# Gated cross-attention on eight cores: sigmoids ahead of squares on ScalarE, and a fused last scaling

**Profiler page.** How to read it: one execution, slowest core, us unless ns; L and a number is a source line. 1 busy time by engine, 2 the same in 40 slices (tenths; PEclk the granted TensorE clock), 3 DMA queues, 4 the chain that set the end, 5 groups by cost and what they waited for, 6 DMA issues and landing times.

```text
span 153.6 us, 1726 instructions; the slowest of 8 cores (149.7 to 153.6 us)
## 1 busy us (share of the span) xinstructions
PE 137.0 (89%) x684; PEld 116.5 (76%) x684; DVE 105.7 (69%) x115; ACT 73.6 (48%) x101; POOL 6.2 (4%) x19
## 2 busy tenths in 40 slices
PE   0099999999999999999999999999999999999600
PEld 0077888888998898888888888888888888888600
DVE  0185835349946773699357899952887995899671
ACT  3154731389809443505684861802974013443640
POOL 1000000000000000000000000000000000042060
PEclk9999999999999999999999999999999999999965
DMA  4899999999993000000000000000693000006115
GB/s 69 250 275 340 352 340 313 356 274 285 335 339 166 0 0 2 0 4 2 0 0 0 0 0 4 0 0 0 181 379 123 4 0 0 0 0 223 50 68 205
DMA packets 4759, 18.97 MB, mean 124 GB/s; under 512 B 528, under 2 KB 656, under 8 KB 3728
## 3 DMA queue, kind: packets, MB, share of 16 engines
q1 hardware_dynamic: 4464, 18.29, 36.5%
q10 hardware_dynamic: 288, 0.59, 1.4%
HBM read 16.78 MB, written 2.10 MB: 123 GB/s over the span
## 4 chain that ended last, share of the span: by engine, by line
PE 80%; DVE 6%; DMA 4%; ACT 3%; issue 1%; POOL 1%; POOLq 1%; DVEq 0%
PE psum L665 75%; PE psum L720 5%; DMA wt_raw<-in_wt 4%; DVE row L569 2%; DVE P L563 2%; ACT P L392 1%; ACT P L387 1%; DVE row L574 1%; POOLq L43 1%; PE psum L750 1%; POOL stat L248 1%; ACT G L392 0%; DVE G L563 0%; DVE P L583 0%; DVEq L43 0%
## 5 line engine op out<-in xcount | busy, mean ns | idle before, releaser
L665 PE MATMUL psum<-g_h,a_h 128*128 128x512 f32 x64 | 25.3, 395 | 0.0
L665 PE MATMUL psum<-g_h,a_l 128*128 128x512 f32 x64 | 25.0, 390 | 0.0
L665 PE MATMUL psum<-g_l,a_h 128*128 128x512 f32 x64 | 24.9, 389 | 0.0
L665 PE MATMUL psum<-wt_h,ct_h 128*128 128x512 f32 x32 | 13.1, 453 | 7.6 <-DVE wt_h L434 7.6
L665 PEld LDWEIGHTS psum<-g_h,a_l 128*128 128x128 f32 x64 | 12.0, 188 | 2.6
L665 PEld LDWEIGHTS psum<-wt_h,ct_h 128*128 128x128 f32 x32 | 7.0, 222 | 9.1 <-ACT ct_h L260 7.5
L665 PEld LDWEIGHTS psum<-g_h,a_h 128*128 128x128 f32 x64 | 12.0, 188 | 2.4
L665 PEld LDWEIGHTS psum<-g_l,a_h 128*128 128x128 f32 x64 | 12.0, 188 | 2.3
L665 PE MATMUL psum<-wt_h,ct_l 128*128 128x512 f32 x32 | 12.5, 432 | 0.0
L260 ACT ACTIVATE T_h<-T_raw 128x2048 fp32r<-128x2048 f32 x4 | 7.6, 1921 | 10.2 <-PE psum L665 10.2
L429 DVE TENSOR_TENSOR g_l<-g_raw,g_h 128x2048 fp32r<-128x2048 f32 x4 | 9.1, 2287 | 4.3 <-ACT g_h L260 4.3
(11 more groups left out here) (109 smaller groups left out, 299.0 us busy)
## 6 DMA issues: line engine op xcount, KB each, us to landing
g_raw<-in_g SPq DMA_DIRECT2D x4, 1024.0 KB, 20.0
B_raw<-in_g SPq DMA_DIRECT2D x3, 1024.0 KB, 10.4
a_raw<-in_xt SPq DMA_DIRECT2D x4, 512.0 KB, 15.2
row<-in_x SPq DMA_DIRECT2D x4, 512.0 KB, 6.8
wt_raw<-in_wt SPq DMA_DIRECT2D x3, 512.0 KB, 10.1
ct_raw<-in_ct SPq DMA_DIRECT2D x4, 256.0 KB, 7.3
T_raw<-in_g SPq DMA_DIRECT2D x1, 1024.0 KB, 13.8
out<-row SPq DMA_DIRECT2D x2, 512.0 KB, 3.0
```

The costliest lines, as they stand in the source:

```text
L665: return nc.tensor.matmul(tile, a, m, start=start, stop=stop, skip_group_check=True)
```

**Starting point.**

- median of 3 runs: 155.52 us (155.25 to 173.69)
- the profiled execution's own time: 155.31 us
- its span, slowest core: 153.6 us
- spans of the 8 cores: 149.7 to 153.6 us
- busy, TensorE / VectorE / ScalarE / GpSimd: 137.0 / 105.7 / 73.6 / 6.2 us
- TensorE's share of the chain that ended last: 80%

**Task.**

```python
memory_proj = einsum('bme,de->bmd', memory, W_mem)
scores = einsum('bnd,bmd->bnm', x, memory_proj) / sqrt(D)        # D = 1024
memory_context = einsum('bnm,bmd->bnd', softmax(scores), memory_proj)
gate = sigmoid(einsum('bnf,df->bnd', concatenate([x, memory_context]), W_gate) + b_gate)
fused = x + gate * memory_context
out = fused * rsqrt(mean(square(fused)) + 1e-6) * norm_w
```

**Change tried.** ScalarE takes the sigmoid of unit 5 ahead of the square of unit 4, and the sigmoid of unit 6 ahead of the square of unit 5. The first half of row tile 1 was weighted by `norm_w` in one VectorE instruction and then scaled in another up to column 384, with ScalarE scaling from 384 on; now one VectorE instruction does both for columns 0 to 511, and ScalarE scales 512 to 1023. The stores follow the same cut.

```diff
-        SPLIT = 384
@@ sync
             sp.wait_ge(scaled, 3)
-            sp.dma_start(out[:, 1, :SPLIT], row[:, 1, :SPLIT]).then_inc(out_done, DMA)
+            sp.dma_start(out[:, 1, HALF[0]], row[:, 1, HALF[0]]).then_inc(out_done, DMA)
@@ scalar
             for i in range(2):
                 act.wait_ge(product_mm, product_done("M3", i))
                 sigmoid(4 + i, bank(U_BANK[i]))
-                square(4 + i)
+            square(4)
             act.wait_ge(product_mm, product_done("M2", 0))
             sigmoid(6, bank(C11_BANK[0]))
+            square(5)
             act.wait_ge(product_mm, product_done("M2", 1))
             sigmoid(7, psum[:, C11_BANK[1], 0:256])
             square(6)
...
-            act.wait_ge(weighted, 3)
+            act.wait_ge(weighted, 2)
             act.wait_ge(rstd_done, NT)
-            nc.scalar.activation(row[:, 1, SPLIT:], row[:, 1, SPLIT:], ACT.Copy, scale=rstd[:, 1:2]
+            nc.scalar.activation(row[:, 1, HALF[1]], row[:, 1, HALF[1]], ACT.Copy, scale=rstd[:, 1:2]
                                  ).then_inc(act_scaled, 1)
             act.wait_ge(act_scaled, 2)
-            act.dma_start(out[:, 1, SPLIT:], row[:, 1, SPLIT:]).then_inc(out_done, DMA)
+            act.dma_start(out[:, 1, HALF[1]], row[:, 1, HALF[1]]).then_inc(out_done, DMA)
@@ vector
             dve.wait_ge(last_done, 1)
-            weigh(1, HALF[0])
-            dve.wait_ge(weighted, 3)
-            dve.wait_ge(rstd_done, NT)
-            nc.vector.tensor_scalar(row[:, 1, :SPLIT], row[:, 1, :SPLIT], rstd[:, 1:2], None, ALU.mult
-                                    ).then_inc(scaled, 1)
+            scale(1, NT, HALF[0])
             scale(0, 3, HALF[0])
```

**After the run.** Run time went down by 0.92%.

The changed kernel takes 153.7 us (median of 22 runs) against 155.29 us for the kernel before; the ratio is 0.9908, with a 95% interval of 0.989 to 0.9926. The ratio is worked out over the 42 executions in the fast state (one of 22 was slow for either kernel) and not from the two medians, which differ by 1.6 us; it means about 1.4 us less.

The account below looks back on a forecast made before the run. The prediction took TensorE to set the pace up to about 139 us, then a tail shared by ScalarE, VectorE and GpSimd. Sum: 155.5 - 1.2 (order) + 0.25 (tail) = 154.6 us, range 154.1 to 155.3.

Parts of the forecast that it names:

- The forecast of the swap: ScalarE's order at the last product's first half: sigmoid ahead of the waiting square keeps 1.2 of VectorE's 1.27 us idle.
- the last 256 columns: End of TensorE's last product: they leave TensorE near 144.6 us, early enough not to hold the steps moved forward.
- taking it out frees nothing on the path: Tail: the separate VectorE weighting only filled the wait for GpSimd's power, so removing it gains 0 us.
- The longer fused scaling: Tail, VectorE behind GpSimd's power: scaling grows from 0.42 us to about 0.74, about 0.25 us more in step time.
- The forecast's tail: Work after the last reduction: removed weighting frees nothing, longer scaling delays row 0's half and output transfers, 0.25 us lost.
- The two terms: ScalarE's new order, 1.2 us gained, and the tail with its longer scaling, 0.25 us lost.

**Why the prediction had the direction right and the gain too small.**

**The main cause.** The kernel became faster by 0.92% (ratio 0.9908) chiefly because one sigmoid on ScalarE no longer stands behind a square that itself waits for VectorE. Before, TensorE finished the first half of its last product at 141.74 us, and ScalarE took its sigmoid only at 142.99; VectorE idled for 1.27 us. With this one swap alone, the kernel took 154.04 us (ratio 0.9917), and from the end of that half to the start of VectorE's last reduction it was 4.5 us in place of 5.7. That stretch is the same with the whole change. The rest, 0.17 us, comes from the tail behind it.

**The forecast of the swap held.** It said that with the sigmoid ahead of that square 1.2 of the 1.27 us would be kept. The traces show 5.72 - 4.53 = 1.19 us, and 1.18 to 1.20 over all cores. The square that had been in front moved behind the sigmoid at no price, as said, and the last 256 columns did not hold the chain up. One statement beside it was off without a price: the forecast let TensorE set the pace up to about 139 us, where the chain that ended last in the kernel before had left TensorE at 130.87 us.

**The step that failed: "taking it out frees nothing on the path".** The forecast read the weighting, a VectorE multiplication of the last row's first half by `norm_w` of 0.69 us, as filler in the time in which VectorE waits for GpSimd's power, and left the power's 1.05 us as it was. But the weighting lengthened the very wait that it filled. It started at 147.99 us and the power at 148.04. Without the weighting the power takes 0.55 us on all cores, and the last scaling starts 0.65 us after the power's start in place of 1.16. With an unneeded VectorE multiplication of the same size put in its place in the changed kernel, both inputs in SBUF, the power took 1.05 us again, the last scaling started 1.09 us after the power's start, and the kernel took 154.19 us in place of 153.7. With one of its inputs in PSUM and the same 0.69 us of VectorE, the power took 0.55 us, the scaling started after 0.59 us, and the kernel took 153.76 us. The intervals of these two runs' ratios overlap, so the difference is shown by the traces and only borne out by the times. The row that should have raised the question was in the trace before. Two earlier powers on GpSimd (L252), each of one column like the last, have different lengths:

```profile
134.60 0.19 POOL L248 TENSOR_TENSOR stat<-stat 128x1 f32<-128x1 f32 x1 [3.34 <-ACT P L392]
134.87 0.55 POOL L252 TENSOR_TENSOR stat<-stat 128x1 f32<-128x1 f32 x1
137.34 0.41 POOL L248 TENSOR_TENSOR stat<-stat 128x1 f32<-128x1 f32 x1 [1.91 <-ACT P L392]
137.82 1.06 POOL L252 TENSOR_TENSOR stat<-stat 128x1 f32<-128x1 f32 x1
```

and VectorE's lines beside these powers:

```profile
134.29 0.69 DVE L587 TENSOR_TENSOR psum<-psum,P 128x512 f32<-128x512 f32 x1
135.08 0.69 DVE L563 TENSOR_TENSOR P<-P,mem 128x512 f32<-128x512 f32 x1
...
137.78 0.69 DVE L563 TENSOR_TENSOR P<-P,mem 128x512 f32<-128x512 f32 x1
```

The power at 134.87 started beside an addition that reads one input from PSUM and took 0.55 us, though a multiplication with two SBUF inputs began 0.21 us after it. The one at 137.82 started 0.04 us behind a multiplication with two SBUF inputs and took 1.06. So 1.05 us was not the power's length, but a length of 0.55 and a wait.

The Trainium skill has this in "SBUF — State Buffer", section "Who interferes with whom": "A DVE instruction with two SBUF inputs contends with a GpSimd instruction that reads SBUF". It also says that a VectorE instruction with at most one SBUF input, outside the two-port modes, does not. The runs agree on both: 1.05 us beside the multiplication with two SBUF inputs, 0.55 us beside the one with a single SBUF input.

**A term that was too small.** The longer fused scaling was put at 0.25 us, although the two instructions' lengths in the trace before already differ by 0.74 - 0.42 = 0.32. From the start of the last scaling to the issue of the last store it went from 1.10 to 1.44 us: 0.34 us. The forecast's tail was thus +0.25 us. The measured one is -0.51 us up to the start of the last scaling and +0.34 behind it, so -0.17 us. With ScalarE's old order and the new tail, the kernel took 154.97 us, ratio 0.9986 with an interval of 0.9967 to 1.0005. That leaves out the 1.0016 that a tail of +0.25 us means, but not 1, so the tail's own gain stands on the traces.

**The sum.** The two terms as measured, -1.19 and -0.17, give -1.36 us, where the forecast had -0.95. The ratio means -1.43 us (0.0092 x 155.29), and its interval includes the sum. The forecast had also started from a median of 155.52 us of three runs; over 22 runs it is 155.29. Of the 0.9 us between the forecast's 154.6 and the measured 153.7, that is 0.2 and the tail 0.4. The rest is not taken apart by any run here; the step from the last store's issue to the end of the span alone varies from 3.1 to 3.9 us between cores in either kernel.

**What to carry to other kernels.**

On an engine whose instructions run in the order of the program, as ScalarE's did here, look for a short instruction whose data is ready and which stands behind one that still waits. The idle time of the engine that it feeds is the prize, and only a gap of that kind is: of the two swaps made here, the one without idle time behind it brought nothing that the traces show.

Work put into a wait "for free" is free only if it doesn't lengthen what is waited for. Before calling it free, compare the duration of the instruction that is waited for with the same instruction elsewhere in the trace; where it has two lengths, see what the neighbouring engine was doing. For a short GpSimd instruction on the path, don't let a VectorE instruction with two SBUF inputs start just ahead of it, or let one input be in PSUM.

**What was not expected of the hardware.**

A GpSimd instruction on a single column that starts 0.04 to 0.05 us behind a VectorE multiplication of 128x512 with two SBUF inputs takes 1.05 us in place of 0.55. In the run with the unneeded multiplication of two SBUF inputs it ended 0.40 us after the VectorE instruction did (145.84 + 1.05 against 145.80 + 0.69). The same VectorE instruction with one PSUM input leaves it at 0.55 us, though both read and write the same number of elements in the same 0.69 us. GpSimd's one-column additions show it too: in the changed kernel 0.18 us at 146.28, but 0.61 us at 145.00, where VectorE had begun its other weighting, two SBUF inputs again, at 144.88. That addition is on the chain that ended last. No run here moved the weighting beside it, so what it costs, at most 0.61 - 0.18 = 0.43 us, is an estimate from these two rows.
